# A quantised feed-forward layer moved from a stage of its own into the loop of the attention behind it

**Trace summary.** One profiled execution on the slowest core, in us unless ns is written; L12 is line 12 of the kernel. 1 busy time (PEld: TensorE's weight loads), 2 busy tenths in 40 slices (PEclk: granted clock), 3 DMA queues, 4 the chain that ended last, 5 costly groups with the idle time before them and its releaser, 6 DMA issues. The chain is left out here.

```text
span 1467.2 us, 25345 instructions
## 1 busy us (share of the span) xinstructions
PE 1262.5 (86%) x7072; PEld 788.9 (54%) x7080; DVE 824.0 (56%) x2131; ACT 637.6 (43%) x1723; POOL 548.6 (37%) x671
## 2 busy tenths in 40 slices
PE   2699999894655499999999999997999999999992
PEld 1234444332332266666666666665777777777771
DVE  6888888834777246556555655654333334343433
ACT  2067666753544244444444444443333333333330
POOL 3344444311000212443433344342303565566552
PEclk9999999967788799999999999999999999999996
DMA  7344444306992100000000000000983666666667
GB/s 224 81 105 104 105 113 111 89 3 206 351 354 88 45 4 8 34 30 34 35 27 28 31 31 31 31 28 32 301 238 58 106 108 105 106 107 108 105 105 197
DMA packets 141066, 146.86 MB, mean 100 GB/s; under 512 B 13772, under 2 KB 133164, under 8 KB 140684
## 3 DMA queue, kind: packets, MB, share of 16 engines
q1 hardware_dynamic: 116875, 114.74, 27.4%
q0 software_dynamic: 24064, 30.57, 12.4%
HBM read 68.70 MB, written 76.16 MB: 99 GB/s over the span
## 5 line engine op out<-in xcount | busy, mean ns | idle before, releaser
L1779 POOL DMA_INDIRECT token_sums<-h_results,h_rows x128 | 198.2, 1548 | 185.1 <-DVE h_results L1758 125.4
L517 ACT ACTIVATE probs<-ps_prob 128x512 f32<-128x512 f32 x256 | 149.0, 597 | 94.3 <-PE ps_prob L287 92.2
L440 DVE TENSOR_REDUCE top<-ps_score 128x2 f32<-128x512 f32 x256 | 169.3, 684 | 18.1 <-PE ps_score L287 15.9
L1624 PE MATMUL h_ps_gu<-w_gu,h_x_t 128*128 x512 | 172.9, 459 | 0.0
L1637 ACT ACTIVATE h_act_gate<-h_ps_gu 128x176 f32<-128x176 f32 x160 | 50.8, 317 | 259.5 <-PE h_ps_gu L1624 259.5
L1743 DVE TENSOR_TENSOR h_h<-h_ps_gu,h_act_gate 128x176 f32<-128x176 f32 x160 | 54.7, 342 | 163.3 <-ACT h_act_gate L1637 163.2
L1613 PE MATMUL h_ps_y<-w_down,h_h_t 88*128 x512 | 134.5, 385 | 0.0
L1151 PE MATMUL g_ps_proj<-w_q,g_x_t 128*128 128x512 f32 x256 | 121.6, 597 | 0.8 <-ACT g_values L1403 0.8
L1204 PE MATMUL g_ps_x<-w_o,g_out_t 128*128 128x256 f32 x512 | 121.3, 380 | 0.7 <-ACT g_out_t L1417 0.7
L1624 PEld LDWEIGHTS h_ps_gu<-w_gu,h_x_t 128*128 128x128 f32 x512 | 95.5, 189 | 36.0 <-issue 0.6
L1034 POOL DMA_INDIRECT expert_rows<-r_xn,r_send_row x96 | 97.3, 1013 | 44.7 <-issue 24.0
(11 more groups left out here) (222 smaller groups left out, 2415.1 us busy)
## 6 DMA issues: line engine op xcount, KB each, us to landing
expert_rows<-empty SPq DMA_DIRECT2D x3, 6800.0 KB, 47.1
h_rows<-expert_rows SPq DMA_DIRECT2D x128, 136.0 KB, 2.6
stack_scratch<-parts SPq DMA_DIRECT2D x192, 64.0 KB, 2.1
w_gu<-in_d_gu SPq DMA_DIRECT2D x32, 352.0 KB
q_stack<-stack_scratch SPq DMA_DIRECT2D x32, 192.0 KB, 3.3
k_stack<-stack_scratch SPq DMA_DIRECT2D x32, 192.0 KB, 4.2
expert_rows<-empty SPq DMA_DIRECT2D x1, 5848.0 KB, 45.2
w_down<-in_d_down SPq DMA_DIRECT2D x32, 176.0 KB
```

What stands on the lines that cost most here:

```text
L440: dve.tensor_reduce(top[:, b % 2, half, j, 2 * couple:2 * couple + 2], ps_score[j][:, :].rearrange("p (k n) -> p k n", k=2), AX, ALU.max). ...
L517: act.activation(probs[:, couple % 2, half, j], ps_prob[j][:, :].rearrange("p (k n) -> p k n", k=2), ACT.Exp, scale=float(HD0) ** -0.5).th ...
L1624: mm = pe.matmul(ps_gu[s % 2][:, 0:2 * FE].unsqueeze(1), x_t[:, (turns(s) - 1) % 2, k, :], up_weights(s, k), start=(k == 0), stop=(k == KE ...
L1779: pool.indirect_dma_start(keep.sums[n % 2][:, :], bass.IndirectOffsetOnAxis(ap=rows[:, n % ROWS_AHEAD, :].bitcast(U32)[:, ROW_TOKEN:ROW_TO ...
```

**Timings so far.**

| What | us |
|---|---|
| Median of 3 runs (1470.09 to 1473.4) | 1472.91 |
| The profiled execution's own time | 1469.11 |
| Its span, first to last instruction | 1467.2 |
| TensorE busy in the span | 1262.5 |
| VectorE, ScalarE, GpSimd busy | 824.0, 637.6, 548.6 |
| Feed-forward layer, first normalisation to the barrier | 344.1 to 481.4 |
| Second attention's first block of tokens added | 545.4 |
| Its last | 1023.6 |

**Reference program.**

```python
def _L0_ffn_ref(x, w_gate, w_up, w_down):          # I = 1024
    def _quant_weight(w):
        scale = jnp.mean(jnp.abs(w)) + EPS
        return jnp.clip(jnp.round(w / scale), -1.0, 1.0), scale
    def _quant_act(x):                               # one scale per token
        s = jnp.max(jnp.abs(x), axis=-1, keepdims=True) / 127.0 + EPS
        return jnp.clip(jnp.round(x / s), -128.0, 127.0), s
    def _qlinear(x, w):
        wq, ws = _quant_weight(w)
        xq, xs = _quant_act(x)
        return jnp.einsum('bsi,oi->bso', xq, wq) * xs * ws
    gate = jax.nn.silu(_qlinear(x, w_gate))
    return _qlinear(gate * _qlinear(x, w_up), w_down)

x = x + tanh(g_xattn[0]) * attention0(layernorm(x), ctx)
x = x + tanh(g_ffn[0])   * _L0_ffn_ref(layernorm(x))
x = x + tanh(g_xattn[1]) * attention1(layernorm(x), ctx)   # 16 heads of 128, 4 key heads, rms norm of q and k
x = x + tanh(g_ffn[1])   * experts(layernorm(x))           # 6 of 32 experts per token, and a shared one
```

**Modification.**

`layer0_ffn` goes, and its work moves into the attention's loop, which becomes `middle_layers`: tile i+4 is quantised, i+3 goes through gate and up, and i+2 comes down, in the step that works on tiles i+1 to i-2 of the attention. The layer has one PSUM bank (`ps_f`), for turned input, gate and up in four pieces of 256 columns each, turned hidden and down; the bank comes free because transposed softmax weights and the values' product now share one (`ps_mix`). silu(g) is taken as (1 + tanh(g/2)) g/2. The rounding steps and scales of the layer move in part to GpSimd. The naming of experts and the hits move from the step's third part to its fourth. Query, key and value weights are loaded during the first attention; the output weights and the zero fills are issued inside the loop's DMA stream. The looped code of the layer becomes unrolled code.

```diff
-            return tuple(b if 0 <= b < NB else None for b in (i + 1, i, i - 1, i - 2))
+            return tuple(b if 0 <= b < NB else None for b in (i + 4, i + 3, i + 2, i + 1, i, i - 1, i - 2))
...
-            for i in range(-1, NB):
+            for i in range(-4, NB):
                 step(i)
...
-        ps_w = bank("ps_w")
-        ps_out = bank("ps_out")
+        ps_mix = bank("ps_mix")
+        ps_f = bank("ps_f")
+        ps_f_bf = ps_f[:, :].bitcast(BF16)
...
         @block.tensor
+            def gate_up(b, k):
+                pe.wait_ge(f_x_read, b + 1)
+                if k:
+                    pe.wait_ge(hidden_ready, 2 * (PIECES * b + k))
+                else:
+                    after(pe, f_done, b)
+                for o in range(2):
+                    for c in range(KD):
+                        mm = pe.matmul(ps_f[:, o * PIECE:(o + 1) * PIECE], x_int_t[:, c, :], w_gu[o][:, c, k * PIECE:(k + 1) * PIECE],
+                                       start=(c == 0), stop=(c == KD - 1))
+                mm.then_inc(gu_ready, 1)
...
             def step(i):
...
                         score(second, g + 1)
                     if first is not None:
                         project(first, g + 1)
+                    if g == 0 and up is not None:
+                        turn_quantised(up)
+                    if g == 1 and down is not None:
+                        turn_hidden(down)
+                    if g >= 2 and up is not None:
+                        gate_up(up, 2 * g - 4)
                     if second is not None:
                         turn_weights(second, g)
...
+                    if g == 1 and down is not None:
+                        come_down(down)
+                    if g >= 2 and up is not None:
+                        gate_up(up, 2 * g - 3)
...
         @block.vector
+            def multiply(b, k):
+                dve.wait_ge(curve_ready, PIECES * b + k + 1)
+                dve.scalar_tensor_tensor(product[:, k % 2, :], curve[:, k % 2, :], 1.0, ps_f[:, 0:PIECE],
+                                         ALU.add, ALU.mult).then_inc(hidden_ready, 1)
+
+            def hide(b, k):
+                if k == 0:
+                    after(dve, h_rounded, b)
+                dve.wait_ge(hidden_ready, 2 * (PIECES * b + k) + 1)
+                dve.scalar_tensor_tensor(hidden[:, k * PIECE:(k + 1) * PIECE], product[:, k % 2, :], gate_scale[:, b % 2, 0:1],
+                                         ps_f[:, PIECE:2 * PIECE], ALU.mult, ALU.mult).then_inc(hidden_ready, 1)
...
             def step(i):
...
                     if first is not None:
                         norm(first, g)
...
-                    if third is not None and g == 2:
+                    if third is not None and g == 3:
                         route.name_experts(dve, third)
                     if second is not None:
                         weights_out(second, g)
-                    if third is not None and g == 2:
+                    if third is not None and g == 3:
                         route.hits(dve, third)
                     if first is not None:
                         power_of(first, g + 1)
-                    if third is not None and g == 2:
+                    if third is not None and g == 3:
                         route.choose(dve, third)
+                    if quant is not None and g == 0:
+                        quantise(quant, 0)
+                    if up is not None and g >= 2:
+                        multiply(up, 2 * g - 4)
+                    if up is not None and g == 2:
+                        hide(up, 0)
+                if up is not None:
+                    hide(up, 2)
                 if first is not None:
                     norm(first, GROUPS)
-                    if first + 1 < NB:
-                        normalise(first + 1)
+                if up is not None:
+                    multiply(up, 3)
+                if down is not None:
+                    normalise(down)
+                if up is not None:
+                    hide(up, 3)
+                if up is not None:
+                    hidden_scale(up, 0)
...
         @block.scalar
+            def curve_of(b, k):
+                act.wait_ge(gu_ready, PIECES * b + k + 1)
+                act.wait_ge(gates_ready, b + 1)
+                after(act, hidden_ready, 2 * (PIECES * b + k) - 3)
+                act.activation(curve[:, k % 2, :], ps_f[:, 0:PIECE], ACT.Tanh, scale=gate_scale[:, b % 2, 0:1]).then_inc(curve_ready, 1)
```

More of the change, by code:

```diff
@@ L234, in _ @@
             load_x(1, EARLY, NB)
+            att = keep.attention
             for k, (src, chunks) in enumerate(((w.gate, KD), (w.up, KD), (w.down, KF))):
@@ L237, in _ @@
                              src.rearrange("(k p) f -> p k f", p=P)).then_inc(f_in[k], 16)
+            for dst, src in ((att.norms[:, :], w.norms), (att.w_k[:, :, :], w.k.rearrange("(k p) n -> p k n", p=P)),
+                             (att.w_v[:, :, :], w.v1.rearrange("(k p) n -> p k n", p=P)),
+                             (att.w_q[:, :, :], w.q.rearrange("(k p) n -> p k n", p=P))):
+                sp.dma_start(dst, src).then_inc(keep.attention_in, 16)
             run(step)
+            sp.wait_ge(keep.attention_in, 4 * 16)
         @block.tensor
@@ L909 @@
+PIECES = 4
+PIECE = F0 // PIECES
 HEADS1, GROUPS, HD1 = 16, 4, 128
@@ L1060, in layer1_attention @@
         w_q, w_k, w_v, w_o, norms, w_in = att.w_q, att.w_k, att.w_v, att.w_o, att.norms, keep.attention_in
+        w_scale, three, down_gate = keep.ffn.scale, keep.ffn.three, keep.ffn.down_gate
+        w_gu = [keep.ffn.ternary[:, k, :].rearrange("p (k f) -> p k f", k=KD) for k in range(2)]
+        w_d = keep.ffn.ternary[:, 2, :].rearrange("p (k n) -> p k n", k=KF)
+        f_xn = sb("f_xn", [P, D])
+        x_top = sb("x_top", [P, 1])
+        x_scale = sb("x_scale", [P, 2, 1])
+        x_inv = sb("x_inv", [P, 2, 1])
+        gate_scale = sb("gate_scale", [P, 2, 3])
+        x_round = sb("x_round", [P, D])
+        x_int = sb("x_int", [P, D], BF16)
+        x_int_t = sb("x_int_t", [P, KD, P], BF16)
+        curve = sb("curve", [P, 2, PIECE])
+        product = sb("product", [P, 2, PIECE])
+        hidden = sb("hidden", [P, F0])
+        h_top = sb("h_top", [P, 1])
+        h_scale = sb("h_scale", [P, 2, 1])
+        h_inv = sb("h_inv", [P, 1])
+        h_mult = sb("h_mult", [P, 2, 1])
+        out_scale = sb("out_scale", [P, 2, 1])
+        h_round = sb("h_round", [P, F0])
+        h_int = sb("h_int", [P, F0], BF16)
+        h_int_t = sb("h_int_t", [P, KF, P], BF16)
+        f_stats = sb("f_stats", [P, 6])
+        empty = keep.empty
         k_weight = sb("k_weight", [P, 1])
@@ L1113, in _, with fill @@
         def _(sp):
-            for dst, src in ((r.w_r[:, :, :], w.router.rearrange("(k p) n -> p k n", p=P)), (r.earlier[:, :], w.earlier),
-                             (r.numbers[:, :], w.numbers)):
-                sp.dma_start(dst, src).then_inc(r.w_in, 16)
-            for dst, src in ((keep.shared_gu[:, :, :, :], w.gu[EXPERTS:].rearrange("e (k p) n -> p e k n", p=P)),
-                             (keep.shared_down[:, :, :, :], w.down_e[EXPERTS:].rearrange("e (k p) n -> p e k n", p=FH))):
-                sp.dma_start(dst, src).then_inc(shared_in, 16)
+            def fill(k):
+                if k < FILLS - 2:
+                    count = min(FILL, ALL_ROWS // P - k * FILL)
+                    rows = keep.rows[k * FILL * P:(k * FILL + count) * P, :].rearrange("(n p) d -> p n d", p=P)
+                    sp.dma_start(rows, empty[:, :].unsqueeze(1).broadcast_to([P, count, ROW])).then_inc(keep.filled, 16)
+                else:
+                    rows = keep.sums[k - FILLS + 2][:, :].rearrange("(n p) d -> p n d", p=P)
+                    sp.dma_start(rows, empty[:, 0:D].unsqueeze(1).broadcast_to([P, SUM_ROWS // P, D])).then_inc(keep.filled, 16)
+            sp.dma_start(keep.tokens[:, :], w.tokens).then_inc(keep.tokens_in, 16)
             for b in range(NB):
@@ L1122, in _ @@
                 sp.dma_start(ctx_t[:, b % 2], w.ctx_t[b].rearrange("(k p) n -> p k n", p=P)).then_inc(ctx_in[b % 2], 16)
+                if b == 1:
+                    sp.dma_start(att.w_o[:, :, :], w.o.rearrange("(h p) n -> p h n", p=P)).then_inc(w_in, 16)
+                    for dst, src in ((r.w_r[:, :, :], w.router.rearrange("(k p) n -> p k n", p=P)), (r.earlier[:, :], w.earlier),
+                                     (r.numbers[:, :], w.numbers)):
+                        sp.dma_start(dst, src).then_inc(r.w_in, 16)
+                    sp.wait_ge(zeros_made, 2)
+                    for k in range(3):
+                        fill(k)
+                elif b == 2:
+                    for k in range(3, FILLS):
+                        fill(k)
+                elif b == 3:
+                    for dst, src in ((keep.shared_gu[:, :, :, :], w.gu[EXPERTS:].rearrange("e (k p) n -> p e k n", p=P)),
```

(195 more changed lines are left out.)

270 lines of the change are left out of this document (22 added, 248 removed).

**Outcome.** Faster: a run takes 2.5% less time than it did.

The changed kernel takes 1431.35 us (1427.89 to 1434.5, median of 4 runs) against 1471.5: the ratio is 0.9751, with an interval of 0.9723 to 0.9778. The profiled execution took 1430.99 us, with a span of 1429.2 us.

The account below looks back on a forecast made before the run. Links between engines pace the old layer stage and TensorE bounds the attention's loop; 104 us saved, 52 of TensorE's work and 29 of idle time returned, sum -23 us: 1450 us, between 1421 and 1482.

Parts of the forecast that it names:

- What is saved: Between first attention and second attention's first full step: stage and lead, some 167 us, become a 63 us lead, saving 104.
- its four parts: The new lead's steps, quantise, up, down and first projections, estimated from one tile's chain at 3, 12, 16 and 32 us.
- TensorE's work counts in full: In the second attention's full steps: one layer tile adds 4.0 us of TensorE's work each, 52 us over 13 steps.
- New idle time: In the full steps: TensorE waits between pieces on one bank, and VectorE's tail delays softmax; 2 to 2.5 us each, about 29.
- VectorE's longer tail: At a full step's end: VectorE, with 6 us more and about 70% busy, delays the next step's softmax.
- The two terms together: Over 13 full steps: TensorE's added work, 52 us, and new idle time, about 29 us.
- The way to the other side: In the full steps: four bank waits and VectorE's tail don't overlap, 6 us each, 78 in all, about 1499 us; slower 0.17.

**Why the prediction was right, and which term was off.**

The main cause of the result: the feed-forward layer was a stage in which the engines waited for one another and TensorE was busy for 76 of 134 us. Put into the attention's loop, which TensorE already filled (busy for 31.1 of a step's 32.2 us), it costs 5.1 us a step, of which 3.6 are TensorE's own work and 1.5 new idle time. From the layer's start to the attention's first scores the time fell from 168.0 to 64.1 us, 103.9 us; the loop gave back 13 steps of 5.1 us, 66 us. With the overlap alone undone, the same code took 1664.8 us, more than before the change, and 21.4 us a tile for the layer instead of 5.1. The forecast was 1450 us, 23 below the kernel before; measured were 1431.35 us, 40 below it by the medians and 38 by the two traces.

- **What is saved.** The prediction put the lead of four steps, from the layer's first normalisation to the attention's first scores, at 63 us in place of about 167, a saving of 104. The trace has 64.1 in place of 168.0. The prediction gave its four parts without their working, and that the sum came so close is in part luck: the three steps without attention took 36 us (340.1 to 376.2) instead of 31, and the fourth 28 instead of 32.
- **TensorE's work counts in full.** The prediction took 4.0 us a step from the timeline of before. TensorE's busy time per step went from 368.48 / 382 x 32.2 = 31.1 us (full steps, 572 to 954 us) to 371.66 / 400 x 37.3 = 34.7 us, 3.6 more. The lengths in the timeline overlap, so their sum is too large: down is shown as 1.04 us, but the next matmuls start 0.88 us after it. That TensorE's work counts in full was shown by doing the eight matmuls of the down projection twice: 0.9 us more of TensorE lengthened the step from 37.3 to 38.2 us.
- **New idle time: the term that was too large.** The prediction put 2 to 2.5 us a step on waits for the one bank and on VectorE's longer tail, 29 us in all. TensorE's idle time rose from 1.1 to 2.6 us a step, by 1.5. Of the bank's four pieces two wait, 1.04 and 0.27 us; the other two find the attention's matmuls in between. At the head of a step TensorE waits 0.65 us for the values, which ScalarE copies behind the softmax exponents and, now, the layer's rounding; no run parts that wait into what ScalarE and what VectorE's longer tail cost. A wait of 0.5 us a step for the normed queries went. The two terms together were predicted at 81 us and are 66, which is the distance between the forecast -23 us and the -38 us between the two traces; some 10 of these 15 us are the idle time and 5 TensorE's work. The differences that the prediction had no term for (-4.0 us before the layer, +1.5 behind the attention, and the 2 us of the attention's stretch beyond the thirteen steps) cancel one another.
- **The way to the other side** (6 us of waits a step, 1499 us) needed all four waits and the tail to stand open. Two of the four pieces found the bank free, and the idle time rose by 1.5 us, not 6. With one product of each piece left out the waits for the bank vanished, and the step fell by only 0.9 us, to 36.4, because most of that waiting moved to the turns of the normed queries.
- **What the prediction passed over.** It did not say what tanh in silu's place is worth. With silu itself in the loop, which needs one product less, the step is 38.9 us and the time 1439.1 us: ScalarE then loads its function table four times a step, 1283 ns each, and TensorE waits 2.6 us for a piece behind them. The overlap with silu brought 1.8% instead of 2.5% (ratios 0.9818 and 0.9751). The Trainium skill (ScalarE: Activation LUTs, "Table sets: the hidden batching unit") lists tanh in the set of exp; the trace agrees, since the loop with tanh and softmax exponents has no load.
- **What mattered little.** Loading the router's tables and the first contexts early, done alone in the kernel before, took 7.5 us off its lead and about 12 us (ratio 0.9917, 0.988 to 0.9953) off its time, so some 7.5 of the 103.9 us saved in the lead may be theirs. The move of the expert choice to the loop's fourth part brought nothing: put back, the kernel took 1423.45 us, ratio 0.9742 (0.9682 to 0.9803) to before.

**What to carry to other kernels.**

A stage that waits on its own links can be worth putting under a loop that one engine fills. What it saves is its whole length less the lead (here 168.0 less 64.1 us); what it costs is its work on the engine that sets the loop, plus the waits that the order of that engine's queue doesn't cover (here 3.6 and 1.5 us a step). Between two uses of one bank put matmuls of the other work that last as long as the bank's round through the other engines; here two of the four gaps were long enough, and the others short by 1.0 and 0.3 us. In a loop that mixes functions of ScalarE, write the new function with one that needs no table load.

**What the runs showed of the hardware.**

TensorE's granted clock was 0.50, the 1.2 GHz level, through 300 us of the layer by itself in its new form, with TensorE busy for 103 of them; in the kernel before, the layer's stage was at 0.78 with TensorE busy for 76 of 134 us, and in the loops it was 1.00. So the same TensorE work is longer outside the loop than in it: eight matmuls of the down projection took 1.89 us in the changed kernel's lead, where the granted clock was 0.50, and 1.04 in its loop, where it was 1.00.

```profile
360.00:370.00 10.00, 4.95 (x24) 2.68 (x24) 2.00 (x5) 2.23 (x4) 3.10 (x5) 0.50 1.13 351
...
363.35 1.89 PE L951 MATMUL g_ps_f<-ternary,g_h_int_t 128*128 128x256 bf16 x8 [1.11 <-ACT g_h_int_t L1326]
...
532.44 1.04 PE L951 MATMUL g_ps_f<-ternary,g_h_int_t 128*128 128x256 bf16 x8
```

GpSimd's subtraction that rounds a hidden tile took 1.5 us for 128x512, where VectorE took 0.7 for the whole 128x1024 in the kernel before:

```profile
L1419 POOL TENSOR_SCALAR g_h_int<-g_h_round 128x512 bf16<-128x512 f32 x22 | 33.1, 1506 | 24.7 <-ACT g_h_round L1321 24.7
```

```profile
L827 DVE TENSOR_SCALAR f_h_int<-f_h_round 128x1024 bf16<-128x1024 f32 x16 | 11.1, 694 | 2.9 <-issue 1.4 <-ACT f_h_round L851 1.2
```

The Trainium skill (GPSIMD Engine Reference, "Engine selection") calls one-input work on GpSimd roughly line-rate; for this operation the measurement decides, 3.0 us against 0.7 a tile. In the loop none of TensorE's waits in its full steps is for it. In the lead it stands on the chain: TensorE waited 5.70 us until the first tile's two halves were rounded.

```profile
358.20 2.94 POOL L1419 TENSOR_SCALAR g_h_int<-g_h_round 128x512 bf16<-128x512 f32 x2 [1.45 <-ACT g_h_round L1321]
...
361.20 1.03 PE L945 MATMUL g_ps_f<-identity_bf,g_h_int 128*128 128x128 bf16 x8 [5.70 <-POOL g_h_int L1419]
```
